# A graph layer with residual and layer norm: one more seven-product piece, other piece numbers, banks given free inside the drain

### Which function is being tuned?

```python
# x: 4096 x 256, adj: 4096 x 4096, weight: 256 x 256, all float32
ts = t[0]
support = x @ weight
y = (1.0 - ts) * support + ts * (adj @ support)
x = _layernorm(x + y, axis=-1)
```

### What does the change do?

Pair 0 gets four seven pieces in place of three; the other pairs keep 7, 7 and 6. Pieces 12 and 14 are among them in place of 5 and 13. The drain uses a third row of `shared`, so that its last read of the banks is signalled (`banks_free`) ahead of its last two writes of z; TensorE waits for that signal where it waited for `v_made`, and one two-block operation takes the place of two. The last pair's drain moves ahead of two low parts, one of which moves behind the first `last_z`. The rows for the residual are loaded at pieces 14 and 15 of their own pair for pairs 1 and 2.

```diff
-SEVEN = ((9, 11, 13), (3, 5, 6, 8, 9, 11, 13), (3, 5, 6, 8, 9, 11, 13), (3, 5, 6, 8, 9, 11))
-FORMED = (5, 6, 8, 9, 11, 13, 3)
+SEVEN = ((9, 11, 12, 14), (3, 6, 8, 9, 11, 12, 14), (3, 6, 8, 9, 11, 12, 14), (3, 6, 8, 9, 11, 12))
+FORMED = (6, 8, 9, 11, 12, 14, 3)
-SPARE = 13
-GIVEN = ((3, 5), (6, 8))
+SPARE = 14
+GIVEN = ((3, 6), (8, 9))
+ROWS_AT = PIECES - 2
-DRAINS = {(1, 0): 0, (2, 0): 1, (3, 0): 2, (3, SEVEN[3][-1] + 2): 3}
+DRAINS = {(1, 0): 0, (2, 0): 1, (3, 0): 2}
-        shared = adj_sum[:, 0, 0:2, :]
+        shared = adj_sum[:, 0, :, :]
...
-                    if q > 0 and k < 2:
-                        if q == 1:
-                            sp.wait_ge(x_lo_made, PIECES)
-                        else:
-                            sp.wait_ge(stored, (q - 1) * 16)
-                        load_rows(q - 1, 4 * k)
-                        load_rows(q - 1, 4 * k + 2)
+                    if q == 1 and k < 2:
+                        sp.wait_ge(x_lo_made, PIECES)
+                        load_rows(0, 4 * k)
+                        load_rows(0, 4 * k + 2)
+                    if 0 < q < PAIRS - 1 and k >= ROWS_AT:
+                        sp.wait_ge(stored, q * 16)
+                        load_rows(q, 4 * (k - ROWS_AT))
+                        load_rows(q, 4 * (k - ROWS_AT) + 2)
...
+            keep_p1(PAIRS - 1)
             act.wait_ge(used, SLOT[PAIRS - 1, LAST - 1] + 1)
...
                 nc.vector.tensor_tensor(shared[:, 1, :], shared[:, 0, :], ps[:, 1, :], ALU.add).then_inc(v_steps, 1)
-                dve.wait_ge(v_steps, steps + 3)
-                nc.vector.tensor_tensor(shared[:, 0, :], shared[:, 0, :], ps[:, 3, :], ALU.add).then_inc(v_steps, 1)
-                add_scaled(1, shared[:, 1, :]).then_inc(v_steps, 1)
+                nc.vector.tensor_tensor(shared[:, 2, :], shared[:, 0, :], ps[:, 3, :], ALU.add).then_inc(v_steps, 1)
                 dve.wait_ge(v_steps, steps + 4)
-                add_scaled(2, shared[:, 0, :]).then_inc(v_steps, 1)
-                dve.wait_ge(v_steps, steps + 5)
-                nc.vector.tensor_tensor(shared[:, 1, :], shared[:, 0, :], ps[:, 1, :], ALU.add).then_inc(v_steps, 1)
-                dve.wait_ge(v_steps, steps + 7)
-                add_scaled(3, shared[:, 1, :]).then_inc(v_made, 1)
+                nc.vector.tensor_tensor(shared[:, 0, :], shared[:, 2, :], ps[:, 1, :], ALU.add).then_inc(banks_free, 1)
+                add_scaled(slice(1, 3), shared[:, 1:3, :]).then_inc(v_steps, 1)
+                dve.wait_ge(banks_free, q + 1)
+                add_scaled(3, shared[:, 0, :]).then_inc(v_made, 1)
...
                     if q == PAIRS - 1 and k == LAST + 1:
                         low_part(LAST + 2, R1_BLOCKS)
+                        drain(q)
                         low_part(LAST + 1, R2_BLOCKS)
-                    if q == PAIRS - 1 and k == LAST + 2:
-                        low_part(LAST + 2, R2_BLOCKS)
...
             last_z(direct(q)[:, 0:2, :], slice(0, 2), ALL_ROWS, 1).then_inc(last_z_made, 1)
+            low_part(LAST + 2, R2_BLOCKS)
...
                 if q > 0 and k == 0:
-                    pe.wait_ge(v_made, q)
+                    pe.wait_ge(banks_free, q)
```

More of the change, by code:

```diff
@@ L200, in gnn_resnorm @@
         v_made = sem("v_made")
+        banks_free = sem("banks_free")
         z_made = sem("z_made")
@@ L581, in drain @@
             def drain(q):
-                ps, steps = joint(q), q * 7
+                ps, steps = joint(q), q * 5
                 dve.wait_ge(sums_used, SUMS[q, SEVEN[q][-1]])
```

### Where does the old version spend its time?

One profiled execution on the slowest core, in us unless ns is written; L12 is line 12 of the kernel. 1 busy time (PEld: TensorE's weight loads), 2 busy tenths in 40 slices (PEclk: granted clock), 3 DMA queues, 4 the chain that ended last, 5 costly groups with the idle time before them and its releaser, 6 DMA issues.

```text
span 368.0 us, 4344 instructions
## 1 busy us (share of the span) xinstructions
PE 360.9 (98%) x1705; PEld 302.7 (82%) x1705; DVE 336.5 (91%) x402; ACT 203.9 (55%) x198; POOL 0.2 (0%) x4
## 2 busy tenths in 40 slices
PE   8999999999999999999999999999999999999993
PEld 6888888888898888888888888888889888888892
DVE  4799999989999999999699999999799999999486
ACT  5768466672553578582452368757055347873012
POOL 0000000000000000000000000000000000000000
PEclk9999999999999999999999999999999999999998
DMA  7999788648536659466552677764863566945002
GB/s 226 393 405 404 249 328 301 236 159 312 215 144 237 235 193 348 188 232 261 221 200 65 280 279 270 281 246 159 303 218 145 187 236 247 332 147 207 2 0 115
DMA packets 20084, 84.69 MB, mean 230 GB/s; under 512 B 2272, under 2 KB 3552, under 8 KB 12128
## 3 DMA queue, kind: packets, MB, share of 16 engines
q1 hardware_dynamic: 18912, 79.96, 58.9%
q10 hardware_dynamic: 1152, 4.46, 3.3%
HBM read 80.22 MB, written 4.19 MB: 229 GB/s over the span
## 4 chain that ended last, share of the span: by engine, by line
PE 98%; DVE 1%; issue 0%; DVEq 0%; ACT 0%; ACTq 0%
PE banks L805 86%; PE banks L893 6%; PE banks L854 4%; PE banks L799 1%; PE banks L838 1%; PE banks L944 0%; DVE rows_x L771 0%; DVE stats L640 0%; DVE rows_x L744 0%; DVE last_std L785 0%; DVEq L113 0%; ACT last_half_std L472 0%; DVE idle L675 0%; DVE last_moments L776 0%; DVE last_rough L781 0%
## 5 line engine op out<-in xcount | busy, mean ns | idle before, releaser
L805 PE MATMUL banks<-adj_lo,x_hi 128*128 128x512 f32 (+1 forms) x385 | 147.3, 382 | 0.0
L805 PE MATMUL banks<-adj_hi,x_hi 128*128 128x512 f32 (+1 forms) x385 | 147.3, 382 | 0.0
L805 PE MATMUL banks<-adj_hi,x_lo 128*128 128x512 f32 (+1 forms) x385 | 147.2, 382 | 0.0
L805 PEld LDWEIGHTS banks<-adj_lo,x_hi 128*128 128x128 f32 x385 | 72.4, 188 | 14.1
L805 PEld LDWEIGHTS banks<-adj_hi,x_lo 128*128 128x128 f32 x385 | 72.4, 188 | 14.1
L805 PEld LDWEIGHTS banks<-adj_hi,x_hi 128*128 128x128 f32 x385 | 72.4, 188 | 13.9
L539 DVE TENSOR_TENSOR adj_lo<-adj_raw,adj_hi 128x2048 fp32r<-128x2048 f32 x34 | 77.3, 2287 | 3.8 <-ACT adj_hi L352 3.4
L352 ACT ACTIVATE adj_hi<-adj_raw 128x2048 fp32r<-128x2048 f32 x36 | 67.8, 1903 | 5.4 <-DMA adj_raw<-adj_cols 5.4
L357 ACT ACTIVATE adj_hi<-adj_raw 128x1024 fp32r<-128x1024 f32 x23 | 24.4, 1062 | 73.4 <-DVE adj_raw L500 73.4
L545 DVE TENSOR_TENSOR adj_lo<-adj_raw,adj_hi 128x1024 fp32r<-128x1024 f32 x46 | 54.2, 1219 | 0.4
L549 DVE TENSOR_TENSOR sum_lo<-adj_sum,sum_hi 128x1536 fp32r<-128x1536 f32 x23 | 40.4, 1755 | 1.4
(11 more groups left out here) (97 smaller groups left out, 351.3 us busy)
## 6 DMA issues: line engine op xcount, KB each, us to landing
adj_raw<-adj_cols SPq DMA_DIRECT2D x59, 1024.0 KB, 5.1
rows_x<-x_pieces SPq DMA_DIRECT2D x31, 256.0 KB, 5.5
z<-x_cols SPq DMA_DIRECT2D x16, 256.0 KB, 5.1
out<-rows_x ACTq DMA_DIRECT2D x3, 1024.0 KB, 4.2
adj_raw<-adj_cols SPq DMA_DIRECT2D x11, 256.0 KB, 6.6
adj_raw<-adj_cols SPq DMA_DIRECT2D x4, 512.0 KB, 8.9
out<-rows_x ACTq DMA_DIRECT2D x1, 768.0 KB, 3.2
adj_raw<-adj_cols SPq DMA_DIRECT2D x2, 128.0 KB, 3.3
```

Source lines behind the costliest of these rows:

```text
L805: mm = nc.tensor.matmul(ps, xp, ap, start=(first and i == 0), stop=(last and i == 2))
```

### How fast was the old version?

| what | value |
|---|---|
| median of 3 runs | 369.83 us (369.5 to 369.84) |
| the profiled execution's own time | 369.79 us |
| its span in the profile | 368.0 us |
| TensorE matmul busy | 360.9 us, 98%, 1705 instructions recorded |
| VectorE busy | 336.5 us, 91% |
| ScalarE busy | 203.9 us, 55% |
| mean granted TensorE clock | 0.996 |
| chain that ended last | TensorE 98%, VectorE 1% |

### What did the forecast say?

The prediction took TensorE's unbroken run of matmuls to bound the kernel: 369.83 us less 0.68 for three matmuls, plus about 0.05, gives 369.2 us, range 368.8 to 369.8.

### Did it help?

About level: a run takes 0.36% more time than it did.

The changed kernel took 371.18 us (median of 7 runs, 370.55 to 371.71) beside 369.83 us for the kernel before on the same chip: a ratio of 1.0036 with a 95% interval of 1.0024 to 1.0048. It is slower, by 1.35 us, and outside the predicted range of 368.8 to 369.8 us. Its runs also spread more: 1.16 us from lowest to highest, where those of before spread 0.46 us. Of the kernel with sums on GpSimd further down, one execution took 522.61 us at a mean granted TensorE clock of 0.657, where all other executions had 0.995 to 0.999, and it is left out of that kernel's ratio.

The account below looks back on a forecast made before the run.

Parts of the forecast that it names:

- TensorE bounds the kernel: Whole kernel: the chain of waits is one unbroken run of matmuls; three fewer in the first pair save 0.68 us.
- the bank hand over: End of first pair: the drain starts 5.44 us before TensorE wants the banks, where it had 10.9 us.
- reaches the drain near 85.6: First pair: VectorE, at the drain at 82.31 us before, gets 4.5 us more work and fills a 1.14 us gap.
- The hand over should just hold: End of first pair: banks come free near 89.0 us, before TensorE begins the next pair at 90.06 us.
- The tail stalls: End of kernel: the last low part ends near 350.0 us, needed near 350.1; at most 0.1 to 0.2 us lost.
- the row loads: Loads of residual rows move into idle queue time and are worth nothing.
- The strongest way to slower: First pair: larger VectorE backlog makes TensorE wait 1.5 to 2 us, about 370.8 us; slower overall had chance 0.08.

### Why was the prediction wrong?

The main cause: in the first pair VectorE has no room for another seven-product piece. The extra piece and the sums of x that moved with it put VectorE 5.8 us behind, more than the 4.9 us that it was ahead of TensorE at piece 15, so TensorE waits 1.66 us there in the profiled run, against 0.68 us saved. With that one piece taken back, and all the rest of the change kept, the kernel took 369.88 us, as before (ratio 1.0001). With eight small VectorE operations (2.1 us) left out of the first pair, and all matmuls kept, it took 369.55 us instead of 371.18, and no matmul started late.

- **TensorE bounds the kernel, and one more seven-product piece takes 0.68 us off it.** Right as to the work: three matmuls of 0.2267 us are gone, and the later pairs run at the old pace without a gap. In the first pair it stopped being the only bound.
- **What may give time back is the bank hand over, when TensorE takes over the banks of the next pair.** Here it failed. The forecast looked at one deadline of VectorE and left the others out: every piece has one. In the trace of before, VectorE had the low part of piece 15 ready at 80.2 us and TensorE wanted it at 85.1, which is 4.9 us of slack; for piece 14 (76.15 against 79.70 us) it was 3.5 us. The load moved by more than that slack, and TensorE waited at pieces 13 and 15, before it came to the hand over. The lines of the kernel before, VectorE's low part of piece 14 and TensorE's first matmuls of pieces 14 and 15:

```profile
73.87 2.28 DVE L539 TENSOR_TENSOR adj_lo<-adj_raw,adj_hi 128x2048 fp32r<-128x2048 f32 x1
...
79.70 0.39 PE L805 MATMUL banks<-adj_hi,x_hi 128*128 128x512 f32 x1
...
85.14 0.39 PE L805 MATMUL banks<-adj_hi,x_hi 128*128 128x512 f32 x1
```

- **VectorE gains 4.5 us of work, less its idle gap of 1.14 us, and reaches the drain near 85.6.** It reached it at 87.88 us. The work of the piece was nearly right (its rows, 7.0 less 2.25, give 4.75; it was rounded to 4.5): in the first pair it is 6.5 us against 2.2, so 4.3. Two things were left out. The sums of x for the new set of pieces, with their low part, moved from piece 5 (early, where VectorE waits for data anyway) to behind piece 11: 1.05 + 0.60 = 1.65 us. And the gap does not fill. VectorE waits there for ScalarE, which has its 2.0 us scaling in front and has itself waited for VectorE's operations just before, so the gap moves along with the load, from 1.14 to 0.92 us. 4.33 + 1.65 - 0.22 = 5.76 us; measured from the low part of piece 5 on, piece 15 is 5.76 us later. Two kernels split this sum: with the moved sums but no extra piece it is 1.44 us later, and with the extra piece alone in the kernel before 4.31 us. The slack at piece 15 becomes 4.9 - 0.7 - 5.8 = -1.6 us; the start was 1.29 us late there and 0.21 us late before.
- **The hand over should just hold.** It did, with 0.3 us to spare, but by luck and not for the reason given. The fifth operation of the drain ends at 91.13 us, 2.1 us later than forecast, and TensorE starts the next pair at 91.43, only because it had waited before. Without those 1.66 us it would have wanted the banks at 89.8 (the forecast had 90.06; in the kernel before the next pair starts at 90.58, not at 90.74) and, by this estimate, waited about 1.3 us there instead. With TensorE made to wait for the end of the drain, in which VectorE combines the banks into z, the kernel took 374.96 us, so the early release is worth 3 to 4 us once the last seven-product piece stands at 14.
- **The tail stalls by at most 0.1 to 0.2 us, the row loads are worth nothing.** Right: no late matmul in the tail, and a kernel with both but without the extra piece takes 369.88 us.
- **The strongest way to slower:** VectorE's backlog is larger than counted, pieces 12 and 14 and the hand over come late together, TensorE waits 1.5 to 2 us, 370.8 us. This was the outcome in kind and nearly in size, with 13 and 15 the late ones and the hand over not, and slower by over 0.2% was given 0.08. The trace of the kernel before spoke for more than that: VectorE is busy 19.8 of the 20 us from 40 to 60. With an engine that full, work added is time lost as soon as the slack is gone.

A single wait that is removed here need not come back as time. With ScalarE's scaling one piece earlier, TensorE's late start at piece 15 fell from 1.29 to 0.21 us, yet the median was 370.98 us. In the trace of that kernel TensorE is late at piece 13 and at piece 3 of the next pair instead, by 0.89 and 0.72 us; VectorE's sums ahead of that piece 3 were ready 0.1 us before they were wanted in the changed kernel, the next deadline with almost no slack. With the heavy pieces at 8, 9, 11 and 14 the wait moved to piece 12 and the kernel took 371.53 us. The extra piece alone, put into the kernel before, cost more, 372.92 us; in its trace TensorE also waits 0.54 us for the drain's end and 1.3 us more around the heavy pieces 3, 5 and 6 of the next pair. The wider spread of the runs fits this: a chain through VectorE that starts with the transfers of the first 26 us hands their variation to the end. That is read from the chain and from the starts in three traces; it was not tested by itself.

### What carries over to other kernels?

Before work is added to an engine that is not the bottleneck but nearly full in a stage (here 57.1 of the 60 us from 20 to 80), list for each hand over in that stage when it is ready and when it is wanted; the least of those differences, not one of them, is what may be spent, and preparations that move together with the work belong in the sum. An idle gap counts as room only if what ends it does not itself wait for the loaded engine. When a removed wait brings nothing, look for the next deadline of the same engine.

### What did the runs show of the hardware that was not expected?

GpSimd and VectorE take turns when both read two inputs from SBUF. Eight 128x128 float32 additions and subtractions, the sums of x for pieces 12 and 14, moved from VectorE to GpSimd, took 0.46 us each where VectorE was idle beside them (in one execution, at a granted TensorE clock of 0.657; VectorE's own 128x1024 operations had their usual 1.23 us there). At the usual clock, beside a busy VectorE, they took 0.79 to 2.44 us (one 0.48), and each ended 0.32 us after the end of the VectorE operation that was running when it started; the recorded time holds the wait. VectorE's next operation was longer in its turn, by 0.14 to 0.27 us (1.22 to 1.49 us for 128x1024, 0.68 to 0.94 us for 128x512). The VectorE operation that had started before the first GpSimd one kept its 2.29 us. Each moved operation cost VectorE about what it had cost as VectorE's own, 1.9 us in all against 2.1 us moved, and the kernel took 371.14 us, no better than the changed kernel's 371.18. Starts and lengths on GpSimd are rough in a profile, but the eight ends agree to 0.01 us.

The Trainium skill, "SBUF — State Buffer", section "Who interferes with whom", says that a VectorE instruction with two inputs in SBUF contends with a GpSimd instruction that reads SBUF, and that the shared ports are an exclusive lock. The trace agrees on both: the eight ends at 0.32 us behind VectorE's are what a lock that is handed from one engine to the other would give, and not a rate shared between them.
